# The mean's term of the second normalization: added by GpSimd to the residual buffer instead of by VectorE to each tile of the output

**Profile.** One profiled execution on the slowest core, in us unless ns is written; L12 is line 12 of the kernel. 1 busy time (PEld: TensorE's weight loads), 2 busy tenths in 40 slices (PEclk: granted clock), 3 DMA queues, 4 the chain that ended last, 5 costly groups with the idle time before them and its releaser, 6 DMA issues.

```text
span 438.6 us, 13237 instructions
## 1 busy us (share of the span) xinstructions
PE 387.7 (88%) x5692; PEld 266.4 (61%) x5692; DVE 348.8 (80%) x679; ACT 327.2 (75%) x407; POOL 182.5 (42%) x110
## 2 busy tenths in 40 slices
PE   0389699799999999899989999899989998898885
PEld 0236256466656677467656677567755766666674
DVE  7977687597887799589968899689958997669864
ACT  2234179868896788778897789778896889779861
POOL 2700003546163262437154344427244716335851
PEclk9999799999998999999999999999999999999999
DMA  7119207900392009700591029400880049001002
GB/s 272 63 42 121 67 3 99 141 3 1 67 120 57 14 29 129 124 13 17 91 150 24 13 58 128 95 13 28 119 133 16 1 92 120 22 13 50 16 31 67
DMA packets 30682, 29.19 MB, mean 67 GB/s; under 512 B 5664, under 2 KB 29280, under 8 KB 30624
## 3 DMA queue, kind: packets, MB, share of 16 engines
q1 hardware_dynamic: 30624, 28.35, 39.0%
HBM read 7.35 MB, written 4.19 MB: 26 GB/s over the span
## 4 chain that ended last, share of the span: by engine, by line
PE 37%; DVE 21%; SPq 17%; DMA 16%; issue 5%; ACT 3%; POOL 1%; POOLq 0%; DVEq 0%; ACTq 0%
SPq L330 12%; DMA x_in<-in_x 10%; PE small L1049 9%; PE big L989 7%; DMA k_stack<-qk_split 6%; DVE negmax L691 5%; PE big L963 3%; PE small L1060 3%; SPq L345 3%; PE big L1008 3%; PE big L1002 3%; DVE y_bufs L730 3%; PE small L1076 2%; DVE g_lo L685 2%; DVE ctxn L741 2%
## 5 line engine op out<-in xcount | busy, mean ns | idle before, releaser
L429 POOL TENSOR_TENSOR p_parts<-probs,p_parts 128x1024 f16<-128x1024 f32 x64 | 137.1, 2154 | 93.3 <-ACT p_parts L539 93.3
L538 ACT ACTIVATE probs<-big,exp_scale 128x1024 f32<-128x1024 f32 x64 | 71.5, 1117 | 29.9 <-PE big L1032 29.8
L691 DVE TENSOR_REDUCE negmax<-big 128x8 f32<-128x1024 f32 x64 | 77.1, 1221 | 7.6 <-PE big L1008 6.7
L539 ACT ACTIVATE p_parts<-big,exp_scale 128x1024 f16<-128x1024 f32 x64 | 71.5, 1117 | 0.0
L1049 PE MATMUL small<-proj_t,g_hi 128*128 128x256 f16 x256 | 59.2, 278 | 0.2 <-DVE ctxn L741 0.2
L1049 PE MATMUL small<-proj_t,g_lo 128*128 128x256 f16 x256 | 58.8, 276 | 0.0
L989 PE MATMUL big<-fc_t,xt_hi 128*128 128x512 f16 x128 | 49.8, 389 | 3.0 <-DVE negmax L691 2.8
L989 PE MATMUL big<-fc_t,xt_lo 128*128 128x512 f16 x128 | 49.5, 387 | 0.0
L516 ACT ACTIVATE gel<-big 128x1024 f32<-128x1024 f32 x32 | 32.7, 1024 | 20.9 <-PE big L989 20.2
L685 DVE SCALAR_TENSOR_TENSOR g_lo<-big,lnw_s,g_hi 128x512 f16<-128x512 f32 x64 | 44.9, 742 | 0.1
L553 ACT ACTIVATE g_hi<-big,lnw_s 128x512 f16<-128x512 f32 x64 | 39.6, 690 | 2.4 <-PE big L1039 2.3
(11 more groups left out here) (130 smaller groups left out, 833.5 us busy)
## 6 DMA issues: line engine op xcount, KB each, us to landing
q_stack<-qk_split SPq DMA_DIRECT2D x48, 128.0 KB, 4.7
k_stack<-qk_split SPq DMA_DIRECT2D x48, 128.0 KB, 7.5
x_in<-in_x SPq DMA_DIRECT2D x8, 512.0 KB, 9.3
out<-y_bufs SPq DMA_DIRECT2D x32, 128.0 KB, 1.8
v_odd<-v_even SPq DMA_DIRECT2D x16, 132.0 KB, 4.8
v_odd<-v_even SPq DMA_DIRECT2D x16, 99.0 KB, 4.7
gel<-in_w_fc SPq DMA_DIRECT2D x1, 1024.0 KB, 7.1
y_bufs<-in_w_proj SPq DMA_DIRECT2D x1, 1024.0 KB, 8.9
```

Of the source, the lines that this page charges most:

```text
L429: g.tensor_tensor(p_lo[:, j % PB], probs[:, j % PB], p_hi[:, j % PB], ALU.subtract).then_inc(*sig(p_lo_ready))
L538: s.activation(probs[:, j % PB].rearrange("p i (u q) -> p u i q", u=2), st, ACT.Exp, scale=exp_scale[:, 0:1]).then_inc(*sig(exp_ready))
L539: s.activation(p_hi[:, j % PB].rearrange("p i (u q) -> p u i q", u=2), st, ACT.Exp, scale=exp_scale[:, 0:1]).then_inc(*sig(p_hi_ready))
L691: v.tensor_reduce(negmax[:, :, j], slot[b, "sa", j][:].rearrange("p a (u k) -> p (a u) k", k=P), AX.X, ALU.max, negate=True).then_inc(*sig ...
```

**Starting point.**

| | before |
|---|---|
| time, median of 3 runs | 439.74 us (438.87 to 441.53) |
| profiled execution: its time, its span | 440.41 us, 438.6 us |
| PE (TensorE matmul) busy | 387.7 us (88%) |
| DVE (VectorE) busy | 348.8 us (80%) |
| ACT (ScalarE) busy | 327.2 us (75%) |
| POOL (GpSimd) busy | 182.5 us (42%) |
| L730, DVE, the addition that the change takes away | 32 times, 1093 ns on average, 484 to 2324 ns |
| L727, DVE, the addition ahead of it | 32 times, 484 ns on average |
| L423, POOL, the residual, 128x1024 | 8 times, 2533 ns in the median |

**Computes.**

```python
x = L0_attn_x                                    # (8, 512, 256)
xn = _layernorm(x, axis=-1)
x = x + _L0_attn_ref(xn, Wq, Wk, Wv, Wo) + _L0_ffn_ref(xn, W_fc, ln_w, ln_b, W_proj)

# _L0_ffn_ref
h = jnp.einsum('btd,hd->bth', x, absmean(W_fc))  # hidden width 1024, ternary weights
h = jax.nn.gelu(h, approximate=False)
h = layernorm(h, ln_w, ln_b)                     # the second normalization
return jnp.einsum('bth,dh->btd', h, absmean(W_proj))
```

**Change tried.** GpSimd gets a new operation, `add_mean`, between the second power and the first low part of a batch: it forms minus mean times rstd, multiplies it with the row of column sums into a new buffer `mean_term` for all four tiles, and adds that to `res`. VectorE's `hidden_scales` loses the small product and `add_projection` its second addition; its first tile waits for `mean_added` where it waited for `res_ready`. VectorE's next `hidden_moments` waits until GpSimd has read the mean.

```diff
@@ -138,6 +138,7 @@
         rstd2 = sb("rstd2", [P, NT], fp32)
         rs2 = sb("rs2", [P, NT], fp32)
         nrm2 = sb("nrm2", [P, NT], fp32)
+        mean_term = sb("mean_term", [P, NT, D], fp32)
         y_bufs = sb("y_bufs", [P, 3, NT, D], fp32)
         y_ffn, y_out = y_bufs[:, 0:2], y_bufs[:, 2]
         proj_raw = y_bufs[:, 0:2].rearrange("p a t n -> p (a t) n")
@@ -205,7 +206,6 @@
         mt_ready = event("mt_ready", 1)
         var_ready = event("var_ready", 1)
         proj_added = event("proj_added", NT)
-        ffn_ready = event("ffn_ready", NT)
         rden_ready = event("rden_ready", NJ)
         ctx_ready = event("ctx_ready", NJ)
         ct_ready = event("ct_ready", 2)
@@ -215,6 +215,8 @@
         max_step = event("max_step", 1)
 
         res_ready = event("res_ready", 1)
+        mean_step = event("mean_step", 2)
+        mean_added = event("mean_added", 1)
         rstd_ready = event("rstd_ready", 1)
         rstd2_ready = event("rstd2_ready", 1)
         p_lo_ready = event("p_lo_ready", NJ)
@@ -424,6 +426,18 @@
                     *sig(res_ready))
 
             @per_batch
+            def add_mean(b):
+
+                wait(pool, b, rstd2_ready, 1)
+                wait(pool, b, res_ready, 1)
+                g.tensor_tensor(nrm2[:], mean2[:], rstd2[:], ALU.mult).then_inc(*sig(mean_step))
+                wait(pool, b, mean_step, 1)
+                g.tensor_tensor(mean_term[:], csum[:, 0:1, :].broadcast_to([P, NT, D]),
+                                nrm2[:].unsqueeze(2).broadcast_to([P, NT, D]), ALU.mult).then_inc(*sig(mean_step))
+                wait(pool, b, mean_step, 2)
+                g.tensor_tensor(res[:], res[:], mean_term[:], ALU.add).then_inc(*sig(mean_added))
+
+            @per_batch
             def lower_part(b, j):
                 wait(pool, b, p_hi_ready, j + 1)
                 g.tensor_tensor(p_lo[:, j % PB], probs[:, j % PB], p_hi[:, j % PB], ALU.subtract).then_inc(
@@ -474,6 +488,7 @@
                 lower_part(p - 1, 6)
                 lower_part(p - 1, 7)
                 hidden_rstd(p)
+                add_mean(p)
                 lower_part(p, 0)
                 lower_part(p, 1)
                 lower_part(p, 2)
@@ -705,6 +720,8 @@
             @per_batch
             def hidden_moments(b):
                 wait(dve, b, square_ready, NT)
+                if b > 0:
+                    wait(dve, b - 1, mean_step, 2)
                 link(v.scalar_tensor_tensor(out=msq[:], in0=gsum[:, 0], scalar=-1.0 / (HID * HID), in1=gsum[:, 0],
                                             op0=ALU.mult, op1=ALU.mult), b, moment_step, 1)
                 link(v.scalar_tensor_tensor(out=var2[:], in0=gsum[:, 1], scalar=1.0 / HID, in1=msq[:],
@@ -715,20 +732,16 @@
             @per_batch
             def hidden_scales(b):
                 wait(dve, b, rstd2_ready, 1)
-                v.tensor_scalar(rs2[:], rstd2[:], pow2[:, 4:5], None, ALU.mult)
-                link(v.tensor_tensor(nrm2[:], mean2[:], rstd2[:], ALU.mult), b, moment_step, 3)
+                link(v.tensor_scalar(rs2[:], rstd2[:], pow2[:, 4:5], None, ALU.mult), b, moment_step, 3)
 
             @per_batch
             def add_projection(b, t):
 
                 wait(dve, b, proj_done, t + 1)
                 if t == 0:
-                    wait(dve, b, res_ready, 1)
+                    wait(dve, b, mean_added, 1)
                 v.scalar_tensor_tensor(out=y_ffn[:, b % 2, t], in0=slot[b, "proj", t][:, 0:D], scalar=rs2[:, t:t + 1],
                                        in1=res[:, t], op0=ALU.mult, op1=ALU.add).then_inc(*sig(proj_added))
-                wait(dve, b, proj_added, t + 1)
-                v.scalar_tensor_tensor(out=y_ffn[:, b % 2, t], in0=csum[:, 0], scalar=nrm2[:, t:t + 1],
-                                       in1=y_ffn[:, b % 2, t], op0=ALU.mult, op1=ALU.add).then_inc(*sig(ffn_ready))
 
             @per_batch
             def scale_context(b, j):
```

**Effect.** The kernel now needs 0.62% more time.

The kernel after took 443.12 us in the median (441.76 to 447.84), the kernel before in the same runs 441.08 us (438.87 to 442.66). The ratio is 1.0062, with a 95% interval of 1.0034 to 1.0091: slower by 2.7 us (1.5 to 4.0). The ratio is not formed from the two medians, which differ by 2.0 us. The profiled execution after took 441.76 us, its span is 439.9 us.

A forecast was written before the change was run, and what follows sets the result against it. The prediction took TensorE to bound the stage where the projection is added, and the last batch to lose by late low parts: 439.7 - 1.5 + 4.0, about 442.2 us, range 437.0 to 446.5.

The forecast's parts named there:

- GpSimd's new work: Ahead of a batch's first low part: tiny product 0.5 us, product and sum 2.54 us each, two waits about 0.2: 5.8 us.
- The loss lies in the last batch: Last batch, without the wait for stacked keys: all four low parts move by 4.8 us, taken as 4.0 us lost.
- Steady batches absorb the late low part: Steady batches: the value matmul starts 1.35 us late, absorbed by TensorE's 1.62 us wait for the stacked keys.
- VectorE's saving: Stage where the projection is added: second additions leave VectorE; gain about 0.2 us a batch, seven times, 1.5 us.
- the strongest case for the other side: Most of the last addition's 1.72 us returns in seven batches, about 10 us against 4 lost: 433.5 us; over 1% faster: 0.12.

**Why the forecast of 442.2 us came out, and which of its steps did not.**

The main cause: in the last batch GpSimd's new work of 4.65 us stands ahead of the low parts of the probabilities (the operands of the value matmul that GpSimd makes), and the next job in TensorE's fixed order needs them. TensorE stood still for 3.20 us there, where it was 0.18 us, and with GpSimd's work put in and its results unused the kernel was as slow, 444.81 us, 1.0112 times (1.004 to 1.0185). With the change in the last batch alone the kernel took 445.21 us against 441.13 us, 1.0092 times the time (1.0064 to 1.0121); with the change in every batch but the last it took 440.95 us, 0.9985 times (0.9943 to 1.0027). With the change everywhere it took 443.12 us against 441.08 us, 1.0062 times. The forecast stood on 439.7 us, the median of three runs; what it forecast is 2.5 us more, and 2.7 us more is what was measured.

- **The loss lies in the last batch, about 4 us: right in place; right in size by luck.** The forecast had the low parts 4.8 us later, of which 4.0 us would reach the end. They came 3.60 us later (5.65 us after the start of the batch's power, the operation of GpSimd ahead of the new work, in place of 2.05 us), and the end came 4.13 us later. In these two executions the sum of the chain is: the projection of the second tile starts 3.33 us later after the power (10.68 in place of 7.35 us), then takes 1.08 us longer (2.93 in place of 1.85 us), and 0.28 us are given back up to the end.
- **GpSimd's new work was sized too large: 5.8 us forecast, 4.65 us measured.** The product and the sum were each priced like the residual, 2.54 us. The product of two repeated rows takes 1.89 us, the sum 2.35 us, the tiny product 0.20 us in place of 0.5 us. The residual itself takes 2.35 us after, too: before the change its row overlaps VectorE's addition (249.98 against an addition from 248.57 to 250.29), and it started beside an instruction that the change removes. With that addition taken away and nothing in its place, the residual's median was 2.36 us as well, where it was 2.53 us.
- **The clock was not in the forecast.** After 3.20 us of standing still TensorE ran the projection of the second tile at a mean granted clock of 0.62, which lies between its two levels of 1.2 and 2.4 GHz, so part of it ran at the lower one. The same is seen in the two other kernels with the new work in the last batch: 0.64 behind 3.21 us of idle with the change there alone, and 0.76 behind 3.39 us with the results unused. With the last batch as before, and with the term left out, the same projection has a clock of 1.00. The Trainium skill's page "TensorE: Matmul & The Clock Gate" (section "What's actually happening") describes two states, half clock when the engine has lately been idle and full clock when it has been kept busy; the trace agrees, with 0.62 behind the idle time and 1.00 without it. The two misses, 1.2 us too much for GpSimd and 1.1 us for the clock left out, nearly cancel, which is luck. How much of the loss is the clock's stays open: in the two kernels whose last batch has no new work on GpSimd, one with the change in the other seven and one with the term left out, the clock fell later, to 0.66 and 0.76 in 430 to 435 us, and from the last power to the end they took 33.87 and 33.71 us against 32.97 us of the kernel before. The three with the new work there took 36.80 to 37.10 us, so by the traces the loss is 2.9 to 4.1 us.
- **Steady batches absorb the late low part: right.** The forecast had the value matmul 1.35 us late against a wait of 1.62 us for the stacked keys. It was 0.31 us late, as GpSimd's work was shorter than forecast, and the wait shrank to 1.20 us; the keys came 11.59 us after the power in place of 11.69 us. The kernel with the change in these seven batches alone shows no loss, 0.9985 times (0.9943 to 1.0027).
- **VectorE's saving is worth little, because TensorE bounds the stage: right in kind, and still a little too large.** The forecast read 0.2 us a batch, 1.5 us in all. The stage from the statistics to the split of the maxima shrank by 0.14 us, from 25.67 to 25.53 us, by an estimate from it 1.0 us in seven batches. It shrank to the same 25.53 us with the term left out on both engines, and that kernel took 441.11 us, 1.0005 times the time before (0.9966 to 1.0044). The three other stages without a fall of the clock show 0.13 to 0.17 us. That also settles the strongest case for the other side, in which the addition's 1.72 us on the chain would come back in each batch, about 10 us: VectorE then waits for TensorE's next scores, 0.73 us ahead of the last maxima. (About 10 us of gain against 4 us of loss gives 433.7 us, not the 433.5 us that the forecast named for it.) That the last addition stands on the chain of waits does not hold in the batch whose row the forecast read, where the chain traced back from the end runs through TensorE from 243.75 to 257 us; it goes through this addition, with 1.73 us, in five other batches, and the stage that holds it at 200.38 us shrank by 0.17 us only. Whether the true gain of the seven batches is 1 us or nothing, the times do not resolve.
- **What was shown and what was only read:** that the loss sits in the last batch, and that GpSimd's work alone makes it whether or not its result is used, is shown by runs. The split of the 4.13 us into 3.33 us of waiting, 1.08 us of clock and 0.28 us given back is read from one execution of each kernel; no run held the clock up through the idle time.

**What to carry to other kernels.**

Look at the last round of a pipelined loop by itself before moving work to an engine that is idle on average: GpSimd was busy for 42% of the span, but in the last round it was the engine that TensorE already waited for (0.25 us for a low part), and 4.65 us of work put ahead of that operation there cost 4.1 us. An instruction on the chain of waits is worth only what the next engine in line has to spare; here a stage with TensorE busy for 25.4 of 26.0 us pays back 0.14 us for 2.2 us less on VectorE. And order the short queue by who waits: a sum that VectorE needs once should not stand ahead of four operands that TensorE needs in turn. That is advice drawn from the loss; no run here put the sum behind the low parts.

**What the runs showed of the hardware that had not been expected.**

- The length of one idle time did not tell whether TensorE's clock would fall. In the profiled execution before, TensorE stood still for 2.91 us (until 85.42) and for 1.89 us (until 132.59) for the stacked keys, and the clock then read 0.66 in 85 to 90 us and 0.74 in 135 to 140 us; but behind 2.34 us (until 374.04) it stayed at 1.00. In the kernel with the change in seven batches it fell behind 1.37 us (until 226.64). After, the late low part split the first two of these idle times into 1.14 and 1.47 us, and into 0.80 and 0.82 us, and the clock stayed at 1.00 in those stretches; whether the splitting is the reason is not shown. The stretch behind the 2.34 us, and the one behind the 1.37 us (the clock is the third figure from the right):

```profile
374.00:376.00 2.00, 1.96 (x62) 1.47 (x62) 1.17 (x1) 0.78 (x2) 0.00 (x0) 1.00 0.04 11
376.00:378.00 2.00, 2.00 (x33) 1.55 (x32) 1.90 (x5) 1.50 (x2) 0.42 (x1) 1.00 0.00 0
```

```profile
228.00:230.00 2.00, 2.00 (x44) 1.29 (x43) 1.42 (x5) 2.00 (x2) 0.00 (x0) 0.65 0.08 24
230.00:232.00 2.00, 2.00 (x11) 1.40 (x10) 1.90 (x9) 0.10 (x1) 1.36 (x2) 0.50 0.00 0
```

- Falls of the clock move single executions by microseconds. The two periods, from one batch's power to the next, with those falls in the execution before hold 1.99 us of the 2.83 us by which the profiled execution after was ahead at the last batch's power. In the kernel with the change in seven batches TensorE stood still for 2.12 us (until 371.68), the clock read 0.62 in 375 to 380 us, and the last such period took 46.56 us in place of 44.00 us before and 43.54 us after. A lead of 2 or 3 us of one profiled execution over another is therefore not yet a gain of the change.
- VectorE's addition that reads only SBUF took 484 to 2324 ns, and 1.72 us where it began at 248.57 while GpSimd's low part ran to 250.02; the addition beside it, which reads one operand from PSUM, took 482 to 485 ns every time. The Trainium skill's page "SBUF — State Buffer" (section "SBUF: two separate sides") calls the ports that GpSimd shares with VectorE an exclusive lock: when a VectorE instruction has two SBUF inputs and the GpSimd instruction reads SBUF too, the one that starts first holds it for the whole instruction and the other waits. The trace agrees, with the end of the addition at 250.29, 0.27 us behind the end of the low part. GpSimd pays as well: its residual, 2.53 us in the median before, took 2.36 us with the addition taken away and nothing in its place.
